# GpSimd applies the base values of three chunks, and three stretches are reordered

**Profile.** One profiled execution on the slowest core, in us unless ns is written; L12 is line 12 of the kernel. 1 busy time (PEld: TensorE's weight loads), 2 busy tenths in 40 slices (PEclk: granted clock), 3 DMA queues, 4 the chain that ended last, 5 costly groups with the idle time before them and its releaser, 6 DMA issues.

```text
span 140.2 us, 3079 instructions
## 1 busy us (share of the span) xinstructions
PE 121.3 (87%) x1252; PEld 101.7 (72%) x1252; DVE 99.5 (71%) x211; ACT 63.9 (46%) x130; POOL 34.3 (24%) x49
## 2 busy tenths in 40 slices
PE   3999859986899989999899989997879997979770
PEld 3687659975899879997898869775557664647450
DVE  6559996282898398985999379978472879692620
ACT  3979698539945586046952057100400452040100
POOL 8950003209201800018000594050030010111000
PEclk9999986999999999999999999999999999999998
DMA  2930000066899995200000000000000000000033
GB/s 84 237 51 0 0 0 5 0 169 142 194 229 212 219 185 118 64 0 0 0 0 5 0 0 0 0 5 0 2 0 5 5 5 0 0 5 0 8 71 77
DMA packets 8078, 7.34 MB, mean 52 GB/s; under 512 B 4734, under 2 KB 6944, under 8 KB 8064
## 3 DMA queue, kind: packets, MB, share of 16 engines
q1 hardware_dynamic: 7456, 6.62, 21.6%
q10 hardware_dynamic: 608, 0.52, 1.5%
HBM read 2.22 MB, written 0.52 MB: 20 GB/s over the span
## 4 chain that ended last, share of the span: by engine, by line
PE 42%; DVE 29%; issue 12%; ACT 6%; DMA 3%; SPq 3%; POOL 1%; POOLq 1%; DVEq 0%; ACTq 0%
PE bank L1080 9%; DVE part L839 7%; PE bank L1125 6%; PE bank L1068 6%; PE bank L1103 4%; DVE prod L831 4%; DVE vd L951 3%; DMA w_v_s<-in_w_v 3%; PE bank L1245 3%; PE bank L1212 3%; PE bank L1041 2%; DVE part L801 2%; PE bank L1114 2%; DVE pooled L957 2%; DVE bn L671 2%
## 5 line engine op out<-in xcount | busy, mean ns | idle before, releaser
L839 DVE TENSOR_TENSOR part<-vd,bank 128x512 f32<-128x512 f32 (+2 forms) x25 | 19.6, 831 | 13.2 <-PE bank L1114 12.3
L831 DVE TENSOR_TENSOR prod<-hat,prod 128x576 f32<-128x576 f32 (+2 forms) x25 | 21.3, 918 | 3.0 <-ACT hat L563 3.0
L1025 PE MATMUL bank<-ones_r 128*128 128x512 f32 x72 | 19.9, 430 | 2.1 <-POOL w_pair L413 2.1
L1125 PE MATMUL bank<-cst,part 128*128 128x128 f32 x168 | 20.3, 273 | 0.8 <-DVE part L839 0.8
L1125 PEld LDWEIGHTS bank<-cst,part 128*128 128x128 f32 x168 | 18.6, 140 | 1.9 <-DVE part L839 1.7
L1025 PEld LDWEIGHTS bank<-ones_r 128*128 128x128 f32 x72 | 14.5, 208 | 5.2 <-POOL w_pair L413 2.1
L1103 PE MATMUL bank<-cst,prod 128*128 128x128 f32 x144 | 17.4, 272 | 0.8 <-ACT vd L505 0.8
L1103 PEld LDWEIGHTS bank<-cst,prod 128*128 128x128 f32 x144 | 16.1, 140 | 1.2 <-ACT vd L505 0.9
L1080 PE MATMUL bank<-w_cross,g_cross 128*128 128x432 f32 (+1 forms) x90 | 16.7, 337 | 0.3 <-DVE w_cross L814 0.3
L326 POOL TENSOR_TENSOR prod<-prod 128x640 f32<-128x640 f32 (+1 forms) x5 | 6.4, 1274 | 41.5 <-DVE prod L831 41.5
L1080 PEld LDWEIGHTS bank<-w_cross,g_cross 128*128 128x128 f32 x90 | 15.4, 205 | 0.9 <-issue 0.4
(11 more groups left out here) (103 smaller groups left out, 184.9 us busy)
## 6 DMA issues: line engine op xcount, KB each, us to landing
vd<-vd SPq DMA_DIRECT2D x2, 840.0 KB, 9.2
vd<-vd SPq DMA_DIRECT2D x2, 784.0 KB, 14.7
vd<-vd SPq DMA_DIRECT2D x2, 300.0 KB, 4.7
prod<-in_w_off SPq DMA_DIRECT2D x1, 486.0 KB, 5.9
vd<-vd SPq DMA_DIRECT2D x2, 224.0 KB, 4.8
w_s<-in_w SPq DMA_DIRECT2D x4, 72.0 KB, 6.4
wc_s<-in_wc SPq DMA_DIRECT2D x2, 144.0 KB, 4.1
wp_s<-in_wp SPq DMA_DIRECT2D x4, 72.0 KB, 2.4
```

The source lines that it names most:

```text
L831: return nc.vector.tensor_tensor(cells[:, STEP0[i]:STEP0[i] + n], hat[:, c % 2, at + 3:at + 3 + n, 0:ck].rearrange("p d (k s) -> p d k s", ...
L839: return nc.vector.tensor_tensor(to.rearrange("p d (q e) -> p d q e", e=HD), moved_by, weights.unsqueeze(3).to_broadcast([P, n, cx, HD]), ...
L1025: nc.tensor.matmul(ps.rearrange("p (a q) -> p a q", q=P), ones_r[:, :], ones_r[:, :].unsqueeze(1).to_broadcast([P, 4, P]), start=True, sto ...
L1125: last = nc.tensor.matmul(comb_bank[:, j * P:(j + 1) * P], part[:, n % PARTS, d, j * P:(j + 1) * P], ident, start=(m == 0 and d == 0 and j ...
```

**Timings so far.**

| | us |
|---|---|
| median of 3 runs (lowest to highest) | 142.0 (140.74 to 142.09) |
| profiled execution, its own time | 142.17 |
| its span, first to last instruction | 140.2 |
| TensorE matmuls busy | 121.3 (87%) |
| TensorE weight loads busy | 101.7 (72%) |
| VectorE busy | 99.5 (71%) |
| ScalarE busy | 63.9 (46%) |
| GpSimd busy | 34.3 (24%) |
| mean granted clock of TensorE, share of full | 0.985 |

**Computes.**

```python
def _L0_conv_ref(x, Wq, Wk, Wv, off_w, off_b, attn_w, attn_b, Wo):   # q and k are not used
    v = jnp.einsum('oc,nchw->nohw', Wv, x)
    offsets = _conv2d(x, off_w, off_b)                    # 3x3, 8 heads x 9 taps x 2
    aw = jax.nn.sigmoid(_conv2d(x, attn_w, attn_b))       # 3x3, 8 heads x 9 taps
    ...
    sampled = corner(y0, x0, wy0 * wx0) + corner(y0, x1, wy0 * wx1) \
            + corner(y1, x0, wy1 * wx0) + corner(y1, x1, wy1 * wx1)   # bilinear samples of v
    head_out = jnp.einsum('nhckxy,nhkxy->nhcxy', sampled, awr)
    return jnp.einsum('oc,nchw->nohw', Wo, combined)

def _L1_conv_ref(x, ...):
    pool1 = top_pool(relu(conv2d(x, p1_w, 1) + p1_b))     # running maximum along y
    pool2 = left_pool(relu(conv2d(x, p2_w, 1) + p2_b))    # running maximum along x
    p_gn1 = group_norm(conv2d(pool1 + pool2, p_w, 1), p_gn_g, p_gn_b)
    gn1 = group_norm(conv2d(x, c1_w, 0), gn1_g, gn1_b)
    return relu(conv2d(relu(p_gn1 + gn1), c2_w, 1) + c2_b)

x = x + _L0_conv_ref(_gn(x), ...)
x = x + _L1_conv_ref(_gn(x), ...)
```

**Modification.** In the second to fourth chunks GpSimd, in place of VectorE, multiplies the values by the base weights, in five instructions (one per row displacement) in place of one; TensorE sums that part last. In the last chunk VectorE makes the base part third, ahead of the last two rows, and the part of row displacement 1 last. In the prologue ScalarE copies the first values out before it finishes the row hats, and TensorE's second chunk does not wait for the first chunk's offsets to be copied. The dummies ahead of the fourth and fifth chunks go from 16 and 10 to 4 and 3. In layer 1 the order of the statistics, the means and the normalisations changes, and with it the numbering of the norms.

```diff
@@ -66,8 +66,8 @@
 BASE0 = 16
 CELLS = 21
 GROUPS = ((0, 8, 2), (8, 16, 5))
-APPLY = ((0,), (1,), (2,), (3, 4))
-TERMS = (4, 4, 4, 4, 5)
+APPLY = (((0,), (1,), (2,), (3, 4), ()),) * 4 + (((0,), (1,), (), (3, 4), (2,)),)
+POOL_BASES = (1, 2, 3)
 VCOLS = W + 3
 PIECES = (0, 5, VCOLS)
 RANGES = ((0, 4), (4, 9), (9, PW))
@@ -75,12 +75,12 @@
 LOW_TAPS = (0, 2, KS)
 BEFORE = (0, 0, 1, 0, 0)
 BETWEEN = ((0, 2), (0,), (0,), (), ())
-WARM_LOAD, WARM_START, WARM_CHUNK = 11, 26, (0, 0, 0, 16, 10)
+WARM_LOAD, WARM_START, WARM_CHUNK = 11, 26, (0, 0, 0, 4, 3)
 WARM_IN = (5, 4, 0)
 PARTS = 5
 
 
-G0, G_IN, G_C1, G_P, NORMS = 0, 1, 3, 5, 7
+G0, G_IN, G_C1, G_P, NORMS = 0, 1, (3, 5), (4, 6), 7
 
 
 C_GB = 0
...
@@ -433,6 +434,21 @@
                 last.then_inc(borders, 1)
 
 
+            def apply_bases(c):
+                x0, w = CHUNKS[c]
+                pool.wait_ge(base_steps, 4 * (c + 1))
+                pool.wait_ge(part_used, ND * c)
+                pool.wait_ge(v_ready, 4)
+                for i in range(ND):
+                    if i:
+                        for piece in moved:
+                            pool.wait_ge(piece[i], 16)
+                    last = nc.gpsimd.tensor_tensor(
+                        part[:, ND - 1, i, 0:w * C].rearrange("p (q e) -> p q e", e=HD),
+                        v[:, i, x0:x0 + w, :].rearrange("p x (h e) -> p (x h) e", e=HD),
+                        cell[:, i, 0:w * HEADS].unsqueeze(2).to_broadcast([P, w * HEADS, HD]), ALU.mult)
+                last.then_inc(base_ready, 1)
+
             pool.wait_ge(g_low, len(RANGES))
             nc.gpsimd.memset(wp_s[:, :, :, :], 0.0).then_inc(wp_zero, 1)
             pool.wait_ge(v_zero, 2)
@@ -444,8 +460,10 @@
             for c in range(NC):
                 pool.wait_ge(prod_ready, ND * (c + 1))
                 if c:
-                    pool.wait_ge(part_ready, ND * c)
+                    pool.wait_ge(base_ready, c)
                 base_sums(c, nc.gpsimd, pool)
+                if c in POOL_BASES:
+                    apply_bases(c)
                 if c == NC - 2:
                     borders_and_mask()
             for s in range(G_IN, NORMS):
@@ -585,8 +603,8 @@
             sizes_and_modulation(0)
             row_distances(0)
             copy_high(2)
+            copy_values(0)
             row_hats(0)
-            copy_values(0)
             short_of(0)
             steps_x(0)
             copy_values(1)
@@ -623,28 +641,27 @@
                                      bias=b12_s[lo, 0:1]).then_inc(r12_ready, 1)
 
             def affine_c(g):
-                act.wait_ge(norm_ready, g + 2)
+                act.wait_ge(norm_ready, G_C1[g] - 1)
                 for r in range(2):
                     last = nc.scalar.activation(c_aff[:, DUO * g + r, :], pair_banks(C1_BANK[g])[:, r],
-                                                ACT.Identity, bias=ab[:, G_C1 + g, 3, r:r + 1],
-                                                scale=ab[:, G_C1 + g, 2, r:r + 1])
+                                                ACT.Identity, bias=ab[:, G_C1[g], 3, r:r + 1],
+                                                scale=ab[:, G_C1[g], 2, r:r + 1])
                 last.then_inc(caff_ready, 1)
 
             def second_input(g):
                 n = DUO * g
                 act.wait_ge(pre_ready, n + 1)
                 nc.scalar.activation(inner(g2, n, 1)[:, 0], rows_cols(pre[:, n, :]), ACT.Relu,
-                                     bias=ab[:, G_P + g, 3, 0:1]).then_inc(g2_ready, 1)
+                                     bias=ab[:, G_P[g], 3, 0:1]).then_inc(g2_ready, 1)
 
             act.wait_ge(ld_vec, 32)
             act.wait_ge(x1_ready, 1)
             nc.scalar.activation(x1_b, x1[:, :, :], ACT.Identity, bias=vec_s[:, 4:5]).then_inc(x1_b_ready, 1)
             branches(0)
             branches(1)
-            affine_c(0)
-            affine_c(1)
-            second_input(0)
-            second_input(1)
+            for g in range(2):
+                affine_c(g)
+                second_input(g)
             for n in range(1, HALF, 2):
                 act.wait_ge(res_ready, n + 1)
                 for half, rows in enumerate((lo, hi)):
...
@@ -839,21 +854,19 @@
                     return nc.vector.tensor_tensor(to.rearrange("p d (q e) -> p d q e", e=HD), moved_by,
                                                    weights.unsqueeze(3).to_broadcast([P, n, cx, HD]), ALU.mult)
 
-                def next_part():
-                    n = applied[0]
-                    applied[0] += 1
+                def part_for(m):
+                    n = ND * c + m
                     if n >= PARTS:
                         ve.wait_ge(part_used, n - PARTS + 1)
                     return part[:, n % PARTS, :, 0:cv]
 
-                def apply_bases():
-                    to = next_part()
+                def apply_bases(m):
+                    to = part_for(m)
                     ve.wait_ge(base_steps, 4 * (c + 1))
-                    last = weighted(to, 0, 0, x0, ND, 2 * VCOLS * C, cell[:, :, 0:cx])
-                    last.then_inc(part_ready, 1)
-
-                def apply_steps(rows):
-                    to = next_part()
+                    weighted(to, 0, 0, x0, ND, 2 * VCOLS * C, cell[:, :, 0:cx]).then_inc(base_ready, 1)
+
+                def apply_steps(m, rows):
+                    to = part_for(m)
                     d = 0
                     for i in rows:
                         if c < 2 and i == 0:
@@ -887,15 +900,17 @@
                 if c == NC - 1:
                     ve.wait_ge(prod_ready, ND * NC)
                     window_test()
-                for m, rows in enumerate(APPLY):
+                for m, rows in enumerate(APPLY[c]):
                     if c and m == 2:
                         residual(c - 1)
-                    apply_steps(rows)
-                if c == NC - 1:
-                    ve.wait_ge(flag_ps, 1)
-                    link(nc.vector.tensor_reduce(vtotal[:, :], bank[1][0:1, 0:2 * NC], AX_X, ALU.add))
-                    nc.vector.tensor_copy(vcount[:, :], vtotal[:, :]).then_inc(flag_sb, 1)
-                apply_bases()
+                    if c == NC - 1 and m == ND - 1:
+                        ve.wait_ge(flag_ps, 1)
+                        link(nc.vector.tensor_reduce(vtotal[:, :], bank[1][0:1, 0:2 * NC], AX_X, ALU.add))
+                        nc.vector.tensor_copy(vcount[:, :], vtotal[:, :]).then_inc(flag_sb, 1)
+                    if rows:
+                        apply_steps(m, rows)
+                    elif c not in POOL_BASES:
+                        apply_bases(m)
 
             def window_test():
                 ve.wait_ge(far_test, NC)
...
@@ -989,17 +1004,17 @@
 
             c1_stats(0)
             pools(0)
-            group_variance(G_C1)
+            group_variance(G_C1[0])
+            pools(1)
+            p_stats(0)
             c1_affine(0)
-            pools(1)
+            group_variance(G_P[0])
             c1_stats(1)
-            p_stats(0)
-            group_variance(G_C1 + 1)
-            group_variance(G_P)
+            both_branches(0)
+            group_variance(G_C1[1])
             c1_affine(1)
-            both_branches(0)
             p_stats(1)
-            group_variance(G_P + 1)
+            group_variance(G_P[1])
             both_branches(1)
             ve.wait_ge(neg_ready, 1)
             ve.wait_ge(x1_b_ready, 1)
@@ -1061,7 +1076,7 @@
 
                 for ready in (g_high, g_shifted):
                     pe.wait_ge(ready, ranges_for(CHUNKS[c][0] + 2 * b + KS))
-                if c and b == 0:
+                if c > 1 and b == 0:
                     pe.wait_ge(u_ready, c)
                 for i, (x, to, kx) in enumerate(fed_by(c, b)):
                     for t in range(2):
@@ -1117,9 +1132,12 @@
 
             def row_sum(c, m):
 
-                w, nd = CHUNKS[c][1], TERMS[m]
+                w, nd = CHUNKS[c][1], sum(STEPS_X[i][1] for i in APPLY[c][m]) or ND
                 n = ND * c + m
-                pe.wait_ge(part_ready, n + 1)
+                if APPLY[c][m]:
+                    pe.wait_ge(part_ready, (ND - 1) * c + sum(1 for rows in APPLY[c][:m + 1] if rows))
+                else:
+                    pe.wait_ge(base_ready, c + 1)
                 for d in range(nd):
                     for j in range(w // 2):
                         last = nc.tensor.matmul(comb_bank[:, j * P:(j + 1) * P], part[:, n % PARTS, d, j * P:(j + 1) * P], ident,
@@ -1252,11 +1270,11 @@
             pe.wait_ge(ld_wp, 64)
             for g in range(2):
                 pe.wait_ge(g1_ready, DUO * (g + 1))
-                branch_conv(g, {4: G_C1} if g else {})
+                branch_conv(g, {4: G_C1[0]} if g else {})
                 skip_conv(g)
             pool_conv(0, {})
-            pool_conv(1, {2: G_C1 + 1, 4: G_P})
-            out_conv(0, {4: G_P + 1})
+            pool_conv(1, {2: G_P[0], 5: G_C1[1]})
+            out_conv(0, {2: G_P[1]})
```

(16 more changed lines are left out.)

**Forecast.** TensorE was taken to bound the second to fourth chunks until the fourth's dummies, where VectorE waits. 0.7 + 4.4 + 2.6 = 7.7 us off 142.0, plus 0.3 us for slower GpSimd pieces, gave 134.6 us (132.0 to 138.0).

**After the run.** Change in run time: -6.3%.

The changed kernel took 132.9 us (median of four executions, 132.1 to 133.0) against 142.05 us of the kernel before on the same chips. The ratio is 0.937, 95% interval 0.930 to 0.945, so the change took 9.1 us off. The profiled execution took 133.01 us, with a span of 131.1 us.

A forecast was written before the change was run, and what follows sets the result against it.

The forecast's parts named there:

- The chunks: Fourth and fifth chunk: 12 dummies fewer give 2.9 us, the fourth chunk's own base product 1.48 us more; 4.4 us.
- GpSimd's five pieces: Fourth chunk: 0.75 us each for 256 columns, 4.1 us with gaps, nearly free; 0.3 us added for slower ones.
- The prologue: Second chunk's first convolution no longer waits for the copy of the offsets; 0.7 us of 1.94 us idle go.
- The clock in the prologue: Ahead of the second chunk's first convolution: shorter TensorE idle could also keep the granted clock up; not counted.
- Layer 1: Waits before the second pooling convolution and both output convolutions go, most of the last one's 1.02 us; 2.6 us.
- The other side: Last chunks: with 19 dummies fewer granted clock falls, TensorE work takes up to 10 us longer, 144 us; slower 0.04.

**Why the time came inside the range, and which terms did not.**

The forecast was 134.6 us (132.0 to 138.0), the measured time 132.9 us. The main cause of the gain is that 26 dummy matmuls stood on TensorE's path ahead of the fourth and fifth chunk: with their number cut to 7 and nothing else changed, the stretch from there to layer 1 fell from 29.70 to 26.45 us, 3.25 us. This is the largest single part of the 9.1 us. In the changed kernel GpSimd's share adds 1.76 us there, the prologue brings 1.18 us, layer 1 1.34 us, and some 1.3 us go with rarer falls of the granted clock.

That the sum came so close is in part luck. At like clock the change is worth 7.8 us, where the forecast had 7.7 us (and 0.3 us taken back for slow GpSimd pieces), but two of its terms were too small by 1.1 us together and one too large by 1.3 us.

**The chunks (forecast 4.4 us, measured 4.98 us): the mechanism right, the sum too small.** It was argued that the dummies hide what VectorE saves, so that 2.9 us come from the dummies and one base product of 1.48 us on top. The runs bear out the mechanism. The term that was too small is the second: the fifth chunk's seven dummies fewer (0.94 us in place of 2.54 us) were not priced, and from the fourth chunk's tap sums to the fifth's it took 11.28 us in place of 13.42 us, 2.14 us less and not 1.48 us; with the dummies alone cut it was 1.01 us less. Ahead of the fourth chunk's tap sums 2.76 us went, with 12 dummies fewer. GpSimd's share alone, with all dummies kept, gained 0.66 us in this stretch, and VectorE's wait for the sums grew to 4.44 us. The dummies alone gained 3.25 us, and taking GpSimd's share back from the changed kernel cost 1.76 us, 1.49 us of it ahead of the fifth chunk. The two are worth more together (4.98 us) than the sum of each alone (3.91 us), since after the dummies had gone VectorE was the path.

**GpSimd's five pieces (forecast 0.75 us each, nearly free, 0.3 us added for slow ones): right, if too dear.** They took 0.63 us each, and the five of the fourth chunk ended at 81.6 us, about when VectorE's last steps did (81.7 us). TensorE did not wait for them, so nothing shows the 0.3 us. The page "SBUF — State Buffer" of the Trainium skill says, under "Who interferes with whom", that a VectorE instruction with at most one SBUF input, outside the 2-port modes, does not contend with GpSimd. The trace agrees: VectorE's steps, which read one operand from PSUM, took 2.42 us for three while the five pieces ran, as in the kernel before with GpSimd idle.

**The prologue (forecast 0.7 us, measured 1.18 us at like clock): mis-sized.** The forecast took 0.7 us off TensorE's 1.94 us of idle time ahead of the second chunk's first convolution, by no longer waiting for the offsets to be copied. The step that failed is what the convolution would wait for instead. The 0.7 us are what is left when both of ScalarE's copies of the second range of columns have ended (18.33 us in the profile of before, where the convolution began at 19.03 us), but the first eight matmuls need only the first of them (`g_pair`). With that wait alone removed, the convolution began 0.15 us after that first copy ended, the idle time fell to 0.68 us, and the stretch from the first convolution to the fourth chunk's dummies was 1.18 us shorter than in a full-clock profile of a kernel that kept the wait. By the times at full clock it was 1.0 us (139.4 against 140.4 us).

**The clock in the prologue (named, not counted; 1.6 us in the profiled executions).** In the profile of before, 12 matmuls took 3.26 us in place of 2.00 us at 20.7 us, at the lower of the two clock levels. Neither a filled gap nor the removed wait by itself kept executions free of falls: half of ten executions with six dummies in the gap, and six of ten without the wait, still had a mean clock under 0.99, though where in them it fell is not recorded. In the profiles the fall at 20 to 24 us came in all three kernels with 1.93 or 1.94 us of idle time there and in none of five executions with 0.53 to 0.69 us; 15 of 49 executions of the kernel before had no fall at all, with the same gap. The changed kernel had falls in 2 of 10, the kernel before in 34 of 49 (on one and the same chip 2 of 6 and 11 of 11). So 7.8 us of the gain hold at like clock, and the rest of 9.1 us, about 1.3 us, goes with rarer falls. Why they are rarer stays open.

**Layer 1 (forecast 2.6 us, measured 1.34 us): mis-sized.** The forecast let three waits of TensorE go, before the second pooling convolution and before both output convolutions, and put no new one in their place. The waits named did go, but for 0.15 us of the last. The step that failed is that the group mean of the second half would be ready when the first output convolution reached it. VectorE's program, as changed, has the skip branch's normalisation ahead of those statistics, and that waits for GpSimd's power. The DVE timeline of the changed kernel:

```profile
117.33 0.23 DVE L710 TENSOR_SCALAR ab<-ab,vec_s 128x2 f32<-128x2 f32 x1 [0.82 <-POOL ab L422]
117.59 0.16 DVE L711 SCALAR_TENSOR_TENSOR ab<-ab 128x2 f32<-128x2 f32 x1
117.79 0.29 DVE L714 TENSOR_SCALAR ab<-ab,vec_s 128x2 f32<-128x2 f32 x1
117.98 0.76 DVE L688 BATCH_NORM_STATS2 bn<-bank 128x6 f32<-128x256 f32 x2
118.78 0.25 DVE L691 BATCH_NORM_AGGREGATE mv<-bn 128x2 f32<-128x6 f32 x2
```

The 0.82 us of waiting and 0.65 us of small work come before the statistics, and TensorE waits 1.28 us for the mean at 119.08 us. That wait, and one of 0.33 us before another mean, gave back half of the 3.1 us of waits before (1.07, 1.01 and 1.02 us). The size is firm: from the first branch convolution to the last output convolution it took 27.41 or 27.42 us in four profiled kernels with the old order, and 26.08 and 26.10 us in two executions of the changed kernel, all at full clock there. The cause of the new wait is read from the traces; no order of layer 1 without it was run.

**The other side (144 us by a clock that falls in the last chunks): did not come.** With fewer dummies the clock was full from 72 to 97 us in the changed kernel's profile. With the dummies alone cut, however, none of ten executions had a mean clock above 0.988, against 9 of 25 of the kernel before at 0.992 or more on the same chip. Its profile shows the lower level from 102 to 106 us, in layer 1, where 144 matmuls took 5.80 us in place of 4.12 us. With VectorE applying the base values again in the changed kernel they took 5.62 us, but 4.12 us in both profiles of the changed kernel itself. Such falls cost the kernel with the dummies cut some of its gain: 1.9 us by the medians, 2.9 to 3.3 us at like clock.

**What to carry to other kernels.**

Work taken off an engine pays only where that engine ends the wait: here 0.66 us with the dummies in place, 1.76 us once they had gone. Matmuls put in to keep the clock up have to be priced like any other work once the engine that issues them is on the path, and the falls that may come without them set against that price. And where the clock falls by chance, compare executions at like clock, or stretches of the trace: the medians gave 1.9 us for a change that was worth 3.25 us in its own stretch.

**What the hardware showed that was not expected.**

- The granted clock fell in 34 of 49 executions of one and the same kernel, and in 16 of 25, 7 of 13 and 11 of 11 by chip. The times stand some 1.5 to 1.7 us apart from one step of the mean clock to the next (0.992 or more, 0.98 to 0.99, 0.97 to 0.98, below). Falls came also in 5 of 10 executions of a kernel with a gap of 1.94 us filled by dummies, at places not recorded.
- GpSimd multiplied 256 columns by a weight broadcast over eight columns each in 0.63 us, while its plain addition of 320 columns took 0.87 us and one of 160 columns 0.53 us; on the line through those two, an estimate for 256 columns is 0.73 us.
